# Reordering the self-attention loop and the queue behind it in a gated transformer block

## What was changed

VectorE's `add_res` moves from behind `norm_p` to directly behind the maxima of its unit (units 2 and 3). `take_logits` moves from behind both maxima of unit 0 to between them. The loads of an expert's weights are queued one pass earlier, at the end of the pass and not at its start, the first in the join with cross attention; ScalarE's four `w_high` pieces move from units 1, 2, 4, 6 to units 0 to 3. In SyncE's list after the loop, `load_x(3)` is asked for before the weights of the last expert and the store of the last base, and `load_x(6)` and `load_x(7)` before the wait for the last scatter.

```diff
@@ sync, self attention @@
             if lo < 0:
-                experts["w_free"](sp, b - 1, 0)
                 load_res(b - 1)
-                experts["load_w"](sp, b - 1, 0)
...
+            if lo < 0 < hi:
+                experts["w_free"](sp, b, 0)
+                experts["load_w"](sp, b, 0)
             if lo < 0:
                 store_base(b - 1)
 
         def join():
             cross["store_last"](sp)
             cross["all_stored"](sp)
+            experts["load_w"](sp, 0, 0)
@@ scalar @@
-                if u in (1, 2, 4, 6) and lo < 0:
-                    experts["w_high"](act, b - 1, 0, (1, 2, 4, 6).index(u))
+                if u < 4 and lo < 0:
+                    experts["w_high"](act, b - 1, 0, u)
@@ vector @@
-        def maxima(b, u):
+        def maxima(b, u, lo):
             g, v = unit(b, u, 2), (u + 2) % UNITS
             for a in range(2):
+                if a == 1 and u == 0 and lo < -1:
+                    dve.wait_ge(logits_done, b - 1)
+                    route["take_logits"](dve, b - 2, ps_m)
                 dve.wait_ge(s_ready, 2 * g + a + 1)
...
                 if live(u, 2, lo, hi):
-                    maxima(b, u)
-                if u == 0 and lo < -1:
-                    dve.wait_ge(logits_done, b - 1)
-                    route["take_logits"](dve, b - 2, ps_m)
+                    maxima(b, u, lo)
+                if u in (2, 3) and lo < 0:
+                    add_res(b - 1, u - 2)
                 routing(b, lo, u, "max")
...
-                if u in (2, 3) and lo < 0:
-                    add_res(b - 1, u - 2)
@@ sync, experts @@
         route["copy_rows"](sp, B - 2, late["xn2"], (late["xn2_ready"], B - 1))
+        load_x(sp, 3)
         w_free(sp, N_W - 1, 0)
         load_w(sp, N_W - 1, 0)
         store_base(B - 1)
-        load_x(sp, 3)
...
         load_x(sp, 5)
+        load_x(sp, 6)
+        load_x(sp, 7)
         sp.wait_ge(*route["scattered"])
         sp.wait_ge(late["base_stored"], 16 * B)
         sp.wait_ge(late["moe_stored"], 16 * B)
         load_base(5, B)
-        load_x(sp, 6)
-        load_x(sp, 7)
```

## The computation

```python
x = x + tanh(g_xattn[0]) * xattn(layernorm(x), ctx, ctx)      # cross attention, 16 heads
x = x + tanh(g_ffn[0])   * ffn(layernorm(x))                  # below

def ffn(X):                                                   # X: [8, 512, 256]
    nx = rmsnorm(X, g1)
    Q, Kc, Vc = nx @ Wq.T, nx @ Wkc.T, nx @ Wvc.T             # 4 query heads of 64, one shared key/value head
    X = X + (softmax(Q Kc^T / 8) Vc).reshape(...) @ Wo.T
    nx = rmsnorm(X, g2)
    logits = nx @ Wr.T + expert_bias                          # 8 experts, top 2 of each token
    combine = softmax over the two largest of softmax(logits)
    shared     = (silu(nx @ sW1.T) * (nx @ sW3.T)) @ sW2.T
    specialist = sum over experts of combine * swiglu_e(nx)
    return X + shared + specialist
```

## The kernel as it stood

| what | before |
|---|---|
| median of 3 runs | 1332.83 us |
| the profiled execution's own time | 1334.75 us |
| its span in the profile | 1332.9 us |
| TensorE busy | 1165.2 us (87%) |
| VectorE busy | 910.2 us (68%) |
| ScalarE busy | 686.0 us (51%) |
| GpSimd busy | 328.9 us (25%) |
| chain that ended last, by engine | PE 66%, DVE 16%, issue 7%, DMA 5%, ACT 3% |

### Its profile

How to read it: one execution, slowest core, us unless ns; L and a number is a source line. 1 busy time by engine, 2 the same in 40 slices (tenths; PEclk the granted TensorE clock), 3 DMA queues, 4 the chain that set the end, 5 groups by cost and what they waited for, 6 DMA issues and landing times.

```text
span 1332.9 us, 23925 instructions
## 1 busy us (share of the span) xinstructions
PE 1165.2 (87%) x6640; PEld 742.4 (56%) x6641; DVE 910.2 (68%) x2075; ACT 686.0 (51%) x1531; POOL 328.9 (25%) x549
## 2 busy tenths in 40 slices
PE   3899999999999999988899988998888679999980
PEld 2344545455454545443566656665667567888860
DVE  4777777777877687753667868886754556666655
ACT  2166666565656565646556655666543224444430
POOL 1001001010101010033233447541442503444440
PEclk9599999999999999989999999999988789999995
DMA  4313332322323232222024235424556322333329
GB/s 111 81 26 72 65 89 64 76 63 62 78 64 88 64 88 60 65 63 80 16 103 135 79 119 181 146 87 133 190 196 207 111 64 65 103 98 100 99 78 376
DMA packets 68822, 134.82 MB, mean 101 GB/s; under 512 B 13216, under 2 KB 37152, under 8 KB 68768
## 3 DMA queue, kind: packets, MB, share of 16 engines
q1 hardware_dynamic: 61088, 112.05, 29.7%
q0 software_dynamic: 6528, 17.90, 3.7%
q10 hardware_dynamic: 1152, 4.19, 0.8%
HBM read 61.16 MB, written 40.98 MB: 77 GB/s over the span
## 4 chain that ended last, share of the span: by engine, by line
PE 66%; DVE 16%; issue 7%; DMA 5%; ACT 3%; SPq 2%; POOL 1%; DVEq 0%; ACTq 0%; POOLq 0%
PE at_ps_s L632 11%; PE at_ps_o L655 8%; PE at_ps_s L1947 8%; PE at_ps_t L643 6%; DVE xa_row_max L516 6%; PE at_ps_t L1232 3%; PE at_ps_m L1263 2%; PE at_ps_m L1934 2%; PE at_ps_m L1196 2%; PE at_ps_m L612 2%; PE at_ps_m L1208 2%; PE at_ps_o L1246 2%; PE at_ps_m L579 2%; PE at_ps_m L1900 2%; DMA mo_xT<-x_moe_scratch 2%
## 5 line engine op out<-in xcount | busy, mean ns | idle before, releaser
L516 DVE TENSOR_REDUCE xa_row_max<-at_ps_s 128x1 f32<-128x512 f32 x512 | 329.4, 684 | 145.9 <-PE at_ps_s L632 144.8
L412 ACT ACTIVATE xa_probs<-at_ps_t 128x512 f32<-128x512 f32 x512 | 285.1, 596 | 187.3 <-PE at_ps_t L643 186.3
L632 PE MATMUL at_ps_s<-xa_k_slab,xa_q_slab 96*128 96x512 f32 x512 | 249.3, 493 | 19.4 <-DMA xa_q_slab<-xa_q_lo 8.7
L643 PE MATMUL at_ps_t<-xa_q_slab,xa_k_slab 100*128 100x512 f32 x512 | 211.7, 417 | 0.4 <-ACT xa_probs L412 0.4
L632 PEld LDWEIGHTS at_ps_s<-xa_k_slab,xa_q_slab 96*128 96x128 f32 x512 | 100.6, 197 | 184.2 <-DVE xa_row_max L516 150.7
L655 PE MATMUL at_ps_o<-xa_probs,xa_v_aug 128*32 128x512 f32 x1024 | 137.4, 608 | 1.0 <-ACT xa_probs L412 0.9
L333 POOL TENSOR_TENSOR xa_tick<-xa_tick 128x1 f32<-128x1 f32 x40 | 7.7, 192 | 452.7 <-PE at_ps_o L655 373.4
L643 PEld LDWEIGHTS at_ps_t<-xa_q_slab,xa_k_slab 100*128 100x128 f32 x512 | 97.8, 192 | 24.2 <-ACT xa_probs L412 11.8
L1755 ACT ACTIVATE mo_s_act<-at_ps_s 128x256 f32<-128x256 f32 x72 | 27.6, 383 | 106.7 <-PE at_ps_s L1947 106.7
L1232 PEld LDWEIGHTS at_ps_t<-xa_ident,sa_probs 128*128 128x128 f32 x512 | 60.8, 147 | 32.4 <-issue 25.5
L941 POOL TENSOR_TENSOR sa_tick<-sa_tick 128x1 f32<-128x1 f32 x90 | 17.8, 203 | 238.7 <-ACT mo_w_hi L1718 96.5
(11 more groups left out here) (217 smaller groups left out, 2437.5 us busy)
## 6 DMA issues: line engine op xcount, KB each, us to landing
mo_x_tiles<-rows_x_scratch SPq DMA_DIRECT2D x72, 129.0 KB, 2.1
xa_k_slab<-xa_k_hi SPq DMA_DIRECT2D x128, 64.0 KB, 2.4
xa_q_slab<-xa_q_hi SPq DMA_DIRECT2D x64, 128.0 KB, 2.4
ro_x_rows<-sa_xn SPq DMA_DIRECT2D x16, 512.0 KB, 4.1
mo_y_in<-rows_y_scratch SPq DMA_DIRECT2D x16, 512.0 KB, 8.7
mo_stage<-in_w13T SPq DMA_DIRECT2D x9, 512.0 KB, 8.3
xa_xt<-in_x SPq DMA_DIRECT2D x8, 512.0 KB, 3.4
xa_k_slab<-xa_k_lo SPq DMA_DIRECT2D x64, 64.0 KB, 2.3
```

What stands on the lines that cost most here:

```text
L412: act.activation(probs[:, i % 8, :], ps_t[:, i % T_BANKS, :], ACT.Exp, scale=DK ** -0.5).then_inc(exp_done, 1)
L516: dve.tensor_reduce(row_max[:, par, t, c:c + 1], ps_s[:, i % S_BANKS, :], AX.X, ALU.max).then_inc(max_done, 1)
L632: pe.matmul(ps_s[:, i % S_BANKS, :], q_slab[0:96, 2 * p + c // 2, t * P:(t + 1) * P], k_slab[0:96, HP * p + c, :], start=True, stop=True). ...
L643: pe.matmul(ps_t[:, i % T_BANKS, :], k_slab[0:100, HP * p + h, c * P:(c + 1) * P], q_slab[0:100, 2 * p + h // 2, :], start=True, stop=True ...
```

## Expected

TensorE was taken to bound the self-attention loop, busy about nine tenths of a 45 us pass. The sum was 1332.8 - 18 (loop waits) - 12 (inputs behind the loop) = 1303 us, range 1290 to 1317 us.

## Measured

The edit saved 3.1% of the run time.

The kernel after takes 1290.57 us (median of 4 runs, 1288.60 to 1293.06) against 1332.68 us before: a ratio of 0.9691, 95% interval 0.966 to 0.9721, or 42 us less. The forecast was 1303 us with 1290 to 1317 us around it: the direction was right, the time came out just inside the lower end, and the gain was two fifths larger than the 30 us forecast.

A forecast was written before the change was run, and what follows sets the result against it.

The forecast's parts named there:

- TensorE's 24.3 us of waits for the residual sums and the logits: Self-attention loop: sums directly behind the maxima start one to two microseconds sooner, TensorE meets them without waiting; 18 us gained.
- ScalarE's 35.3 us of waiting for weights: Self-attention loop: this waiting goes too, but ScalarE has slack, so nothing was counted for it.
- 19.9 us of TensorE's idle time at two input transfers behind the loop: Behind the loop: inputs asked for earlier arrive while TensorE still has work; 12 us gained, as other waits stay.
- The strongest way to the other side: Later normalisation and weight pieces take back 24 us in the loop, the delayed base load 12 us; near 1337 us; slower: 0.02.

## Afterwards

### Why the forecast was right in direction and too small

**The main cause is the place of the residual sums in VectorE's list: 22 to 26 us of the 42.** With the sums alone put back the kernel took 1316.22 us, 25.6 us more than the kernel after (1290.57 us); with the sums alone moved in the kernel before it took 1310.0 us, 22.4 us less (1332.4 us). Before, VectorE first copied the turned probabilities, normalised the next ones and ran routing steps, and only then read out the shared bank in which TensorE's projection had long been finished; TensorE waited 14.5 + 7.7 us for it. Directly behind the maxima the sum meets the projection as it ends: the second projection now follows the first after 3.89 us instead of 6.01 us. Two terms of the forecast were too small: the sums, by 4 to 8 us, and the weight pieces, which stood at nothing, by 6 us.

- *Of TensorE's 24.3 us of waits for the residual sums and the logits, 18 were counted as gained: right in mechanism, too small.* The discount was for the normalisation of the probabilities, which comes 0.7 us later in two units. It cost next to nothing: between 686 and 930 us of the kernel after TensorE waits nowhere for the probabilities, in the last pass 4.2 us, where it waited 3.6 us before. Its idle time in the loop fell by 22.2 us. A pass takes 40.28 us from one first projection to the next (763.21 - 722.93), against 42.5 to 45.4 us for the full passes before (sum to sum; the longest 774.50 - 729.11). About 1.7 us of that longest pass came from TensorE at the lower of its two clock levels (1.2 GHz, half speed): the granted clock was 0.73 and then 0.50 of full speed between 759 and 763 us, after TensorE had been busy throughout 753 to 759 us; eight turns took 1.69 us instead of 0.87, sixteen value products 1.91 instead of 1.02. The loop after shows no clock below 1.00 until 927 us, where its last pass begins, and its TensorE work took 5.5 us less. The forecast had not counted the clock. With the sums alone moved one pass still showed 0.96 (835 to 880 us), so what sets the lower clock off stays open.

- *ScalarE's 35.3 us of waiting for weights were counted as worth nothing, because ScalarE has slack: right about the waits, and still a step that failed.* With the loads put back as well as the four weight pieces, ScalarE waited 33.9 us again, and the time was the same as with the pieces alone put back (1296.29 and 1296.71 us). But the pieces carry something else with them: when the fourth is written, GpSimd subtracts the high part from the weights, 3.44 us over 128x1536 elements, and in the traces the VectorE operation that comes due meanwhile, one with two inputs from SBUF or the normalisation, stands still until it ends. In the kernel before, pieces in units 1, 2, 4 and 6 put that hold at the joint of two passes, where it delayed the normalisation (0.88 us for two became 3.30 us), and in the last pass the base sum (1.27 us became 3.73 us) on which SyncE's next loads hang. Pieces in units 0 to 3 put it in the middle of the pass: in five passes two steps of the routing take 3.53 us together instead of 0.28, and TensorE does not wait. Putting the pieces back alone cost 6.1 us (1296.71 against 1290.57 us). The forecast gave this 0. That the subtraction is the reason is read from the traces, not shown by a run: the edit also moves ScalarE's copies, and TensorE then waited 1.7 us for ScalarE's copy of the values and 3.2 us for the residual sums. With the loads put back as well the loop was as much longer, but mostly through the clock (TensorE's idle time 1.2 us more than in the kernel after, its busy time 4.5 us), so how the loop's part arises stays open.

- *Of 19.9 us of TensorE's idle time at two input transfers behind the loop, 12 were counted as gained: the right transfers, and a size that came near in part by luck.* With the three input loads put back the kernel took 1304.47 us, 13.9 us more. By the traces that stretch is then 15.3 us longer, but only 8.8 us of it are idle time of TensorE; 6.5 us are the same work at a granted clock of 0.82 instead of 0.92, which the forecast had not counted. The last two alone, put back, cost 7.3 us (1297.85 us), so each of the two moves holds about half. The reason is the one given: the input is single-buffered, ScalarE takes its work in order, and an input queued behind a store or a scatter holds up the half-finished batch behind it. The whole stretch behind the loop became 19.2 us shorter, with some 15 us of it from the loads and 4 to 5 us from the weight pieces.

- *What was given back.* Now that the inputs come early, VectorE builds the expert tables just as GpSimd starts its last two subtractions (3.51 and 3.45 us, one after the other), and the first table step takes 7.63 us where it took 0.43 us with the loads put back. TensorE waits 8.1 us for VectorE there. Only a part of this is new: in the kernel before, and with the loads put back, one of the two subtractions held a later table step (3.07 us instead of 0.22), so the hold grew from about 2.8 to 7.2 us. No run took it away, so these microseconds are not shown as a gain that is to be had.

- *The strongest way to the other side* in the forecast, that the later normalisation and the pieces pushed into units 0 to 3 would take back 24 us, and the base load behind two more inputs 12 us, did not come: the pieces in units 0 to 3 were a gain, and so was the new order of the loads. (Its terms add up to 1303 + 24 + 12 = 1339 us, not 1337.)

The parts put back one by one add up to 25.6 + 6.1 + 13.9 = 45.6 us, 5 us more than the whole against the same runs of before (1331.25 - 1290.57 = 40.7 us); with intervals of 2 to 4 us either way on each that is not settled as an overlap. The move of the logits' read-out between the two maxima was not run alone: TensorE's 2.1 us of waits for them are gone in the kernel after, and with the sums alone moved 2.2 us remained.

### What to carry to other kernels

When several producers and one consumer share a bank in turn, the read-out that frees the bank goes in the list of its engine at the place where its input is ready, ahead of work with slack; look for waits of the busy engine whose releaser had been queued behind unrelated work. Before moving a cheap operation on an engine with slack, follow what it triggers on other engines: here ScalarE's waits cost nothing that could be measured, but the GpSimd operation that its copies release held VectorE until it ended, at another operation in each place, and moving the copies alone was worth 6.1 us. After the loop, ask in a queue for what the next stage needs before what has to wait long for a semaphore.

### What the runs showed of the hardware that was not expected

A GpSimd subtraction with its operands in SBUF holds some VectorE operations until it ends. In the loop before, two normalisations over 128x512, which take 0.88 us elsewhere; GpSimd's operation, then VectorE's:

```profile
800.70 3.45 POOL L1771 TENSOR_TENSOR mo_w_lo<-mo_stage,mo_w_hi 128x1536 f32 x1
```

```profile
801.53 3.30 DVE L1110 TENSOR_SCALAR sa_probs<-sa_probs,sa_r_inv 128x512 f32<-128x512 f32 x2
```

In the kernel after, a routing step on 128x32 (the two operations of this line take 0.28 us elsewhere) is held instead:

```profile
778.67 3.68 POOL L1773 TENSOR_TENSOR mo_w_lo<-mo_stage,mo_w_hi 128x1536 f32 x1
```

```profile
778.97 3.53 DVE L1444 TENSOR_TENSOR mo_chosen<-mo_chosen,mo_at 128x32 f32<-128x32 f32 x2
782.42 1.27 DVE L1105 TENSOR_REDUCE sa_neg_max<-at_ps_m 128x1 f32<-128x512 f32 x2
```

VectorE goes on at 782.4 us, when the subtraction ends (778.67 + 3.68 = 782.35). The Trainium skill, SBUF — State Buffer, section "Who interferes with whom", says that GpSimd and VectorE share one pair of ports as an exclusive lock, that a VectorE instruction with two inputs in SBUF contends for it with a GpSimd instruction that reads SBUF, as does one in a two-port mode, and that whichever is issued first keeps it for its whole instruction while the other stands still; the 3.30 and 3.53 us here agree, and so do the 4.07 us of the base sum with the weight pieces put back.

What is not plain from that is what happens between two such operations. In the kernel after VectorE, already waiting, did not get in: it waited from 1011.79 us through both subtractions and the short tick between them:

```profile
1012.07 3.51 POOL L1773 TENSOR_TENSOR mo_w_lo<-mo_stage,mo_w_hi 128x1536 fp32r<-128x1536 f32 x1
1015.53 0.19 POOL L943 TENSOR_TENSOR sa_tick<-sa_tick 128x1 f32<-128x1 f32 x1
1015.68 3.45 POOL L1773 TENSOR_TENSOR mo_w_lo<-mo_stage,mo_w_hi 128x1536 fp32r<-128x1536 f32 x1
```

```profile
1011.79 7.63 DVE L1811 TENSOR_TENSOR mo_n_steps<-mo_n_expert,mo_steps 128x256 f32<-128x256 f32 x1
```

With the weight pieces put back it did get in. There VectorE's same step ended with the first subtraction, a reduction (`mo_n_tiles`) ran at its usual 0.42 us beside the second one, and the next step with two inputs was held by that:

```profile
1018.68 3.52 POOL L1773 TENSOR_TENSOR mo_w_lo<-mo_stage,mo_w_hi 128x1536 fp32r<-128x1536 f32 x1
1022.16 0.37 POOL L943 TENSOR_TENSOR sa_tick<-sa_tick 128x1 f32<-128x1 f32 x1
1022.49 3.47 POOL L1773 TENSOR_TENSOR mo_w_lo<-mo_stage,mo_w_hi 128x1536 fp32r<-128x1536 f32 x1
```

```profile
1018.86 3.62 DVE L1811 TENSOR_TENSOR mo_n_steps<-mo_n_expert,mo_steps 128x256 f32<-128x256 f32 x1
1022.51 0.42 DVE L1813 TENSOR_REDUCE mo_n_tiles<-mo_n_steps 128x8 f32<-128x256 f32 x1
1022.97 3.07 DVE L1814 TENSOR_TENSOR mo_ends<-mo_n_tiles,mo_upto 128x64 f32<-128x64 f32 x1
```

What decides between the two stays open. Both ways VectorE's steps with two inputs were through only when the second subtraction had ended.
